# Value-by-output-weight products of two neighbouring heads issued as one alternating group

## The diff under test

The VW products of an even head are no longer issued in that head's turn. In the turn of the odd head, the products of both are issued, batch by batch, first the even head's into partitions 0-63 and then the odd head's into 64-127. The values of the even head must live until then, so there are four head buffers in place of two; the two new ones lie in `scoresb`, behind the part that holds the split context.

```diff
-        heads = headbuf[:].rearrange("p (a n) -> p a n", a=2)
+        HEAD = 784
...
+        scoresflat = scoresb[:].rearrange("p a n -> p (a n)")
+        heads = [headbuf[:, 0:HEAD], headbuf[:, HEAD:2 * HEAD],
+                 scoresflat[:, 1024:1024 + HEAD], scoresflat[:, 1024 + HEAD:1024 + 2 * HEAD]]
...
-                    hb = heads[:, h % 2, :]
+                    hb = heads[h % 4]
...
-                    if h % 2 == 0:
-                        vw = take_wide(("VW", a, h // 2), among=(2,))
-                    ps, filled = vw
-                    po = T * (h % 2)
-                    for b in range(B):
-                        m = mm(ps[po:po + T, b * D:(b + 1) * D], hb[:, 257 + b * T:257 + (b + 1) * T],
-                               wo[:, h % GROUP, :], start=True, stop=True)
                     if h % 2 == 1:
+                        ps, filled = take_wide(("VW", a, h // 2), among=(2,))
+                        for b in range(B):
+                            for g in (h - 1, h):
+                                po = T * (g % 2)
+                                m = mm(ps[po:po + T, b * D:(b + 1) * D], heads[g % 4][:, 257 + b * T:257 + (b + 1) * T],
+                                       weights2(a, g)[3][:, g % GROUP, :], start=True, stop=True)
                         m.then_inc(filled, 1)
```

More of the change, by code:

```diff
@@ L1386, in head2 @@
                 ps = wide_ps[:, wide.slot(key), :]
-                v.tensor_copy(heads[:, h % 2, 513:769], ps[:, 512:768]).then_inc(wide.drained[wide.slot(key)], 1)
+                v.tensor_copy(heads[h % 4][:, 513:769], ps[:, 512:768]).then_inc(wide.drained[wide.slot(key)], 1)
                 v.tensor_tensor(vwb[:, :], ps[0:16, 768:1024], vwb[:, :], ALU.add
```

## The program it belongs to

```python
def _cross_attention(q_in, kv_in, wq, bq, wk, bk, wv, bv, wo, bo, bias_k, bias_v):
    qh = (q_in @ wq + bq).reshape(b, q_len, H, K)      # H = 16, K = 128
    kh = (kv_in @ wk + bk).reshape(b, t, H, K)         # t = 64
    vh = (kv_in @ wv + bv).reshape(b, t, H, K)
    kh = jnp.concatenate([kh, broadcast(bias_k)], axis=1)
    vh = jnp.concatenate([vh, broadcast(bias_v)], axis=1)
    weights = softmax(einsum('bqhk,bthk->bhqt', qh, kh) / sqrt(K))
    ctx = einsum('bhqt,bthk->bqhk', weights, vh).reshape(b, q_len, H * K)
    return ctx @ wo + bo
...
x = res + _cross_attention(h, xf_1, wq1, ...)
x = res + _cross_attention(h, xf_2, wq2, ...)
```

## The kernel as it stood

| | |
|---|---|
| measured, median of 3 runs | 919.29 us (918.73 to 924.12) |
| span of the profiled execution | 921.3 us |
| TensorE matmuls (PE) busy | 830.0 us (90%), 4823 records |
| TensorE weight loads (PEld) busy | 615.4 us (67%) |
| VectorE (DVE) busy | 549.2 us (60%) |
| ScalarE (ACT) busy | 407.6 us (44%) |
| GpSimd (POOL) busy | 364.8 us (40%) |
| chain that ended last | PE 70%, DVE 13%, issue 6%, POOL 5%, ACT 4% |
| of it, the line of the VW products (L741) | 7% |

### Its profile

The page is one execution under the profiler, slowest core; times in us unless marked ns, Lnnn a source line. Parts: engine busy times, 40 slices in busy tenths (PEclk is TensorE's granted clock), DMA queues, the critical chain, the costliest instruction groups (busy, mean ns, idle before and its releaser), DMA issues.

```text
span 921.3 us, 13090 instructions
## 1 busy us (share of the span) xinstructions
PE 830.0 (90%) x4823; PEld 615.4 (67%) x4823; DVE 549.2 (60%) x1090; ACT 407.6 (44%) x965; POOL 364.8 (40%) x384
## 2 busy tenths in 40 slices
PE   3899999999399799689999999999999879877798
PEld 3788888877289355466665676666566668734588
DVE  3665757664944599655545665333279666559744
ACT  1676676856232377634432232444223232148331
POOL 3474544545600488651203662000076542247400
PEclk9999999999799999999999999999999989889799
DMA  6300000000000500002422000212100000200001
GB/s 180 124 2 1 1 1 1 1 1 2 0 1 7 177 1 1 1 1 92 137 92 92 1 1 1 82 58 101 37 0 1 1 1 1 91 1 1 1 12 35
DMA packets 24004, 30.87 MB, mean 34 GB/s; under 512 B 3628, under 2 KB 16773, under 8 KB 23941
## 3 DMA queue, kind: packets, MB, share of 16 engines
q1 hardware_dynamic: 23400, 30.03, 10.0%
q10 hardware_dynamic: 540, 0.01, 0.0%
HBM read 28.98 MB, written 1.05 MB: 33 GB/s over the span
## 4 chain that ended last, share of the span: by engine, by line
PE 70%; DVE 13%; issue 6%; POOL 5%; ACT 4%; ACTq 1%; DMA 1%; POOLq 0%; DVEq 0%
PE wide_ps L436 8%; PE narrow_ps L455 7%; PE narrow_ps L607 7%; PE wide_ps L741 7%; PE wide_ps L755 6%; PE wide_ps L483 6%; PE wide_ps L707 5%; PE narrow_ps L790 5%; PE wide_ps L728 3%; DVE scoresb L1227 2%; DVE mx L1236 2%; PE wide_ps L416 2%; PE wide_ps L709 2%; POOL probs L1519 2%; DVE sums L1243 2%
## 5 line engine op out<-in xcount | busy, mean ns | idle before, releaser
L912 ACT ACTIVATE probsT<-wide_ps 128x640 f32<-128x640 f32 (+1 forms) x104 | 86.0, 827 | 137.9 <-PE wide_ps L483 137.0
L1511 POOL TENSOR_TENSOR scoresb<-scoresb,mx 128x768 f32<-128x768 f32 (+1 forms) x40 | 70.7, 1767 | 191.3 <-DVE mx L1234 151.1
L1531 POOL TENSOR_TENSOR probs<-scoresb,rcp 128x512 f32<-128x512 f32 (+1 forms) x128 | 91.3, 735 | 78.1 <-DVE rcp L1311 78.1
L483 PE MATMUL wide_ps<-ident,probs 128*128 128x128 f32 x640 | 90.6, 280 | 29.1 <-POOL probs L1519 23.7
L483 PEld LDWEIGHTS wide_ps<-ident,probs 128*128 128x128 f32 x640 | 73.1, 143 | 56.5 <-issue 54.9
L1497 POOL TENSOR_TENSOR rstd<-veps,mhalf 128x1 f32<-128x1 f32 x56 | 32.0, 572 | 159.5 <-DVE veps L1162 159.5
L607 PE MATMUL narrow_ps<-probsT,vpad 128*64 128x128 f32 x640 | 83.4, 278 | 1.4 <-ACT xq L912 1.4
L1519 POOL TENSOR_TENSOR probs<-scoresb,rcp 128x1024 f32<-128x1024 f32 x40 | 78.8, 1971 | 7.8 <-DVE rcp L1244 7.8
L607 PEld LDWEIGHTS narrow_ps<-probsT,vpad 128*64 128x64 f32 x640 | 68.2, 137 | 13.8 <-issue 11.1
L436 PE MATMUL wide_ps<-xq_r,wstream_r 128*128 128x512 f32 x192 | 64.4, 419 | 8.5 <-issue 6.8
L912 ACT ACTIVATE headbuf<-wide_ps,col 128x256 f32<-128x256 f32 x68 | 28.5, 470 | 96.2 <-PE wide_ps L711 85.4
(11 more groups left out here) (161 smaller groups left out, 1644.3 us busy)
## 6 DMA issues: line engine op xcount, KB each, us to landing
wstream<-in_L_xattn_wq SPq DMA_DIRECT2D x8, 512.0 KB, 4.1
wstream<-in_L_xattn_wk SPq DMA_DIRECT2D x8, 512.0 KB, 5.0
wstream<-in_L_xattn_wv SPq DMA_DIRECT2D x8, 512.0 KB, 6.1
wstream<-in_L_xattn_wo SPq DMA_DIRECT2D x8, 512.0 KB, 7.6
wstream<-in_L_xattn_mlp_w SPq DMA_DIRECT2D x2, 1024.0 KB, 6.0
wstream<-in_L_xattn_w_fc SPq DMA_DIRECT2D x2, 1024.0 KB, 6.8
xq<-in_x SPq DMA_DIRECT2D x1, 1024.0 KB, 5.8
wstream<-in_L_xattn_fc_w SPq DMA_DIRECT2D x1, 1024.0 KB, 5.1
```

Source lines behind the costliest of these rows:

```text
L483: m = nc.tensor.transpose(ps[:, j * P:(j + 1) * P], probs[:, u % 2, j * P:(j + 1) * P], ident[:])
L912: nc.scalar.activation(dst, src, ACT.Identity, **kw).then_inc(ring.drained[ring.slot(key)], 1)
L1511: g.tensor_tensor(s3[:, first:], s3[:, first:], mx[:, u % 3, first:].unsqueeze(2).broadcast_to([P, 16 - first, n_scores]), ALU.subtract).t ...
L1531: g.tensor_tensor(probs[:, u % 2, o:o + 2 * n].rearrange("p (i k) -> p i k", i=2), s3[:, :, lo:hi], rcp[:, u % 3, 0:2].unsqueeze(2).broadc ...
```

## Measured

The edit saved 3.5% of the run time.

The changed kernel took 889.70 us (median of 4 runs, 887.71 to 891.57), against 921.25 us for the kernel before, measured again beside it (median of 4, 918.73 to 924.12). The ratio is 0.9645, 95% interval 0.9618 to 0.9672. The profiled execution has a span of 886.0 us, 35.3 us less than the one before; it is the shortest of the four runs after (887.71 us), so it flatters the change a little.

The account below looks back on a forecast made before the run. TensorE was taken as the bound in the head-by-head stage. Pairing saves 1.85 us in each of 16 pairs, 29.5 us in all, with a few us allowed for waits: 890 us predicted, range 884 to 900.

Parts of the forecast that it names:

- The spacing that it was built on: VW products: with two partition groups, records follow each other every 0.11 us, half of today's 0.22 us.
- What was to be given back: Even head's turn without VW, 3.75 us: waits for PSUM slot 0's drain (0.36 us to spare) and weight ring; a few us.
- The way to the other side: 64-wide weight loads don't overlap; shorter even turns wait some 0.3 us a pair: about 924 us; slower by over 1%: 0.02.
- the second layer's sixteen records: Second layer: sixteen records alternating over four 32-partition groups take 0.64 us, under 0.03 us apart; eight full-width take 1.06 us.

## Review

### Why the prediction was right

**The main cause, shown.** The two heads' products write different halves of the PSUM partitions, and TensorE runs products for different halves at the same time. Sixteen records of a pair hold the chain for 1.88 us, as long as the eight records of one head did before (1.87 us). With the same order of products but both heads in partitions 0-63 the pair took 3.60 us and the kernel 917.6 us (923.6 us for the kernel before beside it); with the halves apart it is 1.88 us and 889.7 us (921.25 us beside it).

**The sum.** The forecast was 2.0 us for a pair in place of 3.9 us, 1.85 us saved in each of 16 pairs, 29.5 us, and so 890 us. The chain shows 1.88 us in place of 2 x 1.87 = 3.74 us, 1.86 us saved, 29.8 us. The time was 889.7 us. The spacing that it was built on, half of 0.22 us on average, is what the trace shows: two records start together (within 0.01 us) every 0.216 us.

**Where the sum was coarse.** The whole saving was put down to overlap. Overlap alone is 1.72 us a pair (3.60 to 1.88). The rest of the 2.08 us by which a pair of heads got shorter (11.38 us to 9.30 us) comes with visiting the VW products once a pair and not twice, and with the four buffers that this takes: with the pairing but no overlap a pair of heads took 419.95 - 408.92 = 11.03 us against 11.38 us before, 0.35 us less, 5.6 us over 16 pairs, and that kernel measured 0.68% below the kernel before, about 6 us. Part of it is at the border behind the VW products: the key and value products that follow hold the chain for 1.61 us after VW and 1.41 us after cB, and the border behind VW is now crossed half as often. The forecast had no term for it.

**What was to be given back.** A few us were allowed for waits in the short turns, where TensorE would want PSUM slot 0 0.36 us after its drain ends. Next to nothing was lost: the weights for the next products began to load 0.08 us after the drain's end (410.50 against 410.42), a thinner margin than 0.36 us, but TensorE's waits show none for this drain. Apart from differences of up to 0.4 us in other lines, one line of before is gone from them and one of after is new (total us, times, longest us):

```profile
PE wide_ps L741 <- ACT actT L912: 0.9, 4, 0.2
...
PE wide_ps L731 <- DVE region L1404: 0.7, 2, 0.4
```

About 0.9 us of waiting for ScalarE in front of the VW products is gone, and 0.7 us for VectorE's copy of G has come. So the saving came out a little above the forecast's 29.5 us: 31.6 us between the medians (921.25 to 889.70), 35.3 us between the two profiled spans. That the predicted time was met almost exactly is partly luck: it starts from 919.29 us, the lowest of three medians of the kernel before, 2.0 us under the 921.25 us measured beside the changed kernel, and the saving was 2.1 us larger than forecast; the two cancel.

**The way to the other side.** The fear was that products with 64-wide weight loads would not overlap, at about 924 us. The kernel without overlap took 917.6 us, and in the changed kernel the overlap was there: the second layer's sixteen records over four groups of 32 partitions (0.64 us, against 1.06 us for eight of full width) were a fair guide to two groups of 64.

The Trainium skill, "TensorEngine Tiling (Array Packing)", in "Theoretical Speedup" gives up to 2x for a small dimension of at most 64, and in "Key Properties" says that tiles work independently. The trace agrees: 3.60 us to 1.88 us is 1.91x.

### What to carry to other kernels

Where a line of matmuls fills only half of the output partitions and TensorE is what the chain of waits lies on, look at the spacing of its records: if they start one by one (here every 0.216 us), pair them with products for the other half, and issue them in turn. The halves should alternate closely: with one product of each head in turn a pair took 1.88 us, with two of one and then two of the other 1.93 us, with all four of one and then all four of the other 2.79 us, and with both heads in one half 3.60 us. This was measured for fp32 products of 64 output partitions by 256 columns alone. Before counting on it, look for a line in the same trace that already alternates, and check that what feeds the shorter turn (here the drain of one PSUM slot) still arrives in time.

### What the runs showed that was not expected

A product for a free half did not wait for the one ahead of it in the program, although the kernel before was described above as one in which TensorE works in program order. With two products of the even head, then two of the odd head, and again, two records were under way from the first instant, so the third product in the program started beside the first while the second was waiting for its half. With all four of the even head before the four of the odd head, eight of sixteen records started two by two, while strict order would let only the last even and the first odd product overlap, four records: the odd head's first product must have started when the even head's third did, with the fourth still waiting. The reach was one waiting product in both runs. The trace does not name the head of a record: that two which start together are one of each head follows from the run with both heads in one half, where records started one by one. That the program on the chip keeps the order of the kernel's lines is taken as given and not shown; how the reach is made, and whether it is longer for other shapes, was not tried. The Trainium skill, "TensorE: Matmul & The Clock Gate", in "Part 3: Packing small matmuls" has matmuls start in strict program order. With the order taken as given, the records say otherwise: with four and then four a pair took 2.79 us where strict order would need fourteen slots of 0.216 us and the tail, about 3.2 us, and the kernel took 905.0 us where strict order was expected to give about 910 us.
